# Unused products of TensorE ahead of 64 single waits

### What is the reference?

```python
x = x + _L0_xattn_ref(_layernorm(x), ctx, ctx, ...)         # causal
x = x + _L0_ffn_ref(_layernorm(x), weight)                  # x @ sign(weight).T
x = x + _L1_xattn_ref(_layernorm(x), ctx, ctx, ...)         # causal
x = x + _L1_ffn_ref(_layernorm(x), gate_w, ...)             # 16 experts, 2 per token, and 2 shared ones
x = x + _L2_xattn_ref(ctx, _layernorm(x), mask, ...)        # given mask, layernorm of q, k and v
x = x + _L2_ffn_ref(_layernorm(x), w_gate, w_up, w_down)    # quantised gate, up and down
x = x + _L3_xattn_ref(_layernorm(x), ctx, ctx)              # no mask, no projections
x = x + _L3_ffn_ref(_layernorm(x), qweights, ...)           # below
...
def _L3_ffn_ref(x, qweights, scales, biases, lora_a, lora_b, ln_gamma, ln_beta):
    h = x
    for blk in range(3):
        i0, i1 = (2 * blk, 2 * blk + 1)
        y = _qlora_linear(h, qweights[i0], scales[i0], biases[i0], lora_a[i0], lora_b[i0])
        y = _layernorm(y, ln_gamma[blk], ln_beta[blk])
        y = jax.nn.gelu(y, approximate=False)
        y = _qlora_linear(y, qweights[i1], scales[i1], biases[i1], lora_a[i1], lora_b[i1])
        h = y + h
    return h
```

### What was edited?

A table gives, for each of 64 steps of TensorE, how many products without use stand ahead of the step's wait; together they are 473. Each multiplies a 128x128 bf16 identity with 512 columns of a constant and writes into the PSUM bank that the step has claimed and overwrites right after. Where the claim of the bank stood behind the wait, it now stands ahead of it, so that the bank is free for the products. Nothing else changes; steps that the table doesn't list get no product.

```diff
+IDLE = {
+    "turn_max": {(0, 0, 3): 2, (1, 5, 2): 20, (1, 6, 3): 8, (1, 7, 2): 5, (2, 5, 0): 3, (2, 6, 0): 3, (2, 7,
+        0): 3, (3, 5, 0): 5},
+    "turn": {('l0f', 1): 2, ('l1f', 0): 3, ('l1f', 1): 5, ('l0f', 7): 19, ('l1f', 7): 13, ('l2a', 4): 20,
+        ('l3a', 1): 8, ('l3f', 7): 7},
+    "maxima": {(0, 3, 0): 3, (1, 2, 0): 7, (0, 4, 0): 6, (0, 5, 0): 3},
+    "output": {(0, 5, 0): 8, (3, 0, 3): 3, (3, 6, 0): 8, (3, 7, 0): 8},
+    "tile_up": {0: 9, 9: 4, 18: 7, 38: 2},
+    "project_in": {(1, 7): 16},
+    "tile_turn": {31: 17},
+    "down": {0: 3, 2: 3, 4: 3, 6: 4, 8: 3, 10: 3, 12: 3, 14: 3},
+    "values": {(3, 0, 1): 4, (2, 4, 2): 13, (2, 5, 2): 13, (2, 6, 2): 13, (2, 7, 2): 11, (3, 5, 2): 13, (3, 6,
+        2): 13, (3, 7, 2): 15},
+    "project_out": {(2, 4): 9, (2, 5): 9, (2, 6): 9, (2, 7): 2},
+    "down_turn": {8: 5, 10: 5, 12: 5, 13: 3, 14: 5},
+    "block_turn": {(0, 3): 3, (0, 4): 4, (1, 4): 5, (1, 5): 6, (1, 6): 9, (0, 7): 3, (2, 6): 8, (1, 7): 18,
+        (2, 7): 18},
+}
...
+            def idle(t, step, key):
+
+                for _ in range(IDLE[step].get(key, 0)):
+                    mm(t, ident_b[:, :], diag_s[:, :, :, :].rearrange("p l j t -> p (l j t)"), start=True, stop=True,
+                       skip_group_check=True)
...
                 def turn(p, b):
+                    t = claim(pe, ("xt", p, b))
+                    idle(t, "turn", (p, b))
                     pe.wait_ge(*ln_done.at((p, b, SJ - 1)))
-                    turn_tokens(("xt", p, b), normed_of(p, b))
+                    turn_tokens(("xt", p, b), normed_of(p, b), t)
...
                 def turn_max(L, b, hg):
+                    t = claim(pe, ("t", L, b, hg))
+                    idle(t, "turn_max", (L, b, hg))
                     pe.wait_ge(*max_made.at((L, b, hg)))
-                    t = claim(pe, ("t", L, b, hg))
...
                     t = claim(pe, ("o", L, b, hg))
+                    idle(t, "values", (L, b, hg))
                     wait_all_drained(pe, [("s", L, b, hg, h4) for h4 in range(HPG)])
...
                 def block_turn(n, b):
+                    t = claim(pe, ("yt", n, b))
+                    idle(t, "block_turn", (n, b))
                     pe.wait_ge(*ln_done.at((("y", n), b, SJ - 1)))
-                    turn_tokens(("yt", n, b), y_set(b)[0])
+                    turn_tokens(("yt", n, b), y_set(b)[0], t)
```

More of the change, by code:

```diff
@@ L875, in feature_out, with token_out @@
                 last.then_inc(*tile_filled(key))
-            def token_out(key, weight, act_t):
-                t = claim(pe, key)
+            def token_out(key, weight, act_t, t=None):
+                t = claim(pe, key) if t is None else t
                 for a in range(SJ):
@@ L883, in token_out, with turn_tokens @@
                 last.then_inc(*tile_filled(key))
-            def turn_tokens(key, tok):
-                t = claim(pe, key)
+            def turn_tokens(key, tok, t=None):
+                t = claim(pe, key) if t is None else t
                 for kt in range(KT):
@@ L894, in head, with score_for_max @@
                 return t[0:rows, r, h // 2, h % 2, c0:c0 + n]
-            def score_for_max(L, b, hg, h4):
+            def score_for_max(t, L, b, hg, h4):
                 r, h = side(L, b), hg * HPG + h4
                 key = ("m", L, b, hg, h4)
-                t = claim(pe, key, "m")
                 for j in range(SJ):
@@ L969, in maxima @@
                         pe.wait_ge(*const_ready.at("last"))
+                    t = claim(pe, ("m", L, b, *divmod(h, HPG)), "m")
                     if h == 0:
+                        idle(t, "maxima", (L, b, h))
                         pe.wait_ge(*stacked["k"][side(L, b)].at((L, b, NSPLIT - 1)))
@@ L974, in maxima @@
                             pe.wait_ge(*mask_ready.at((b, 1)))
-                    score_for_max(L, b, *divmod(h, HPG))
+                    score_for_max(t, L, b, *divmod(h, HPG))
                 def turn_max(L, b, hg):
+                    t = claim(pe, ("t", L, b, hg))
+                    idle(t, "turn_max", (L, b, hg))
                     pe.wait_ge(*max_made.at((L, b, hg)))
-                    t = claim(pe, ("t", L, b, hg))
                     for j in range(SJ):
@@ L1005, in output @@
                 def output(L, b, hg):
+                    t = claim(pe, ("ot", L, b, hg))
+                    idle(t, "output", (L, b, hg))
                     wait_drained(pe, ("o", L, b, hg))
-                    t = claim(pe, ("ot", L, b, hg))
                     for a in range(SJ):
@@ L1012, in project_in @@
                 def project_in(L, b):
+                    t = claim(pe, ("op", L, b))
+                    idle(t, "project_in", (L, b))
                     wait_drained(pe, ("ot", L, b, HG - 1))
-                    turn_tokens(("op", L, b), o_tok[:, side(L, b), :, :])
+                    turn_tokens(("op", L, b), o_tok[:, side(L, b), :, :], t)
                 def project_out(L, b):
                     pe.wait_ge(*load["wo"].at(0))
+                    t = claim(pe, ("wo", L, b))
+                    idle(t, "project_out", (L, b))
                     wait_drained(pe, ("op", L, b))
-                    token_out(("wo", L, b), wo[:, L, :, :], o_t[:, :, :])
+                    token_out(("wo", L, b), wo[:, L, :, :], o_t[:, :, :], t)
                 def ffn0(b):
@@ L1075, in tile_turn @@
                 def tile_turn(i):
+                    t = claim(pe, ("gt", i))
+                    idle(t, "tile_turn", i)
                     pe.wait_ge(*x_tile_in[i % RING].at(i))
-                    t = claim(pe, ("gt", i))
                     for kt in range(KT):
@@ L1082, in tile_up @@
                 def tile_up(i):
+                    t = claim(pe, ("gu", i))
+                    idle(t, "tile_up", i)
                     wait_drained(pe, ("gt", i))
                     pe.wait_ge(*w_tile_in[i % RING].at(i))
-                    t = claim(pe, ("gu", i))
                     for n in range(2):
@@ L1133, in down_turn @@
                     a = T % SJ
+                    t = claim(pe, ("ht", T))
+                    idle(t, "down_turn", T)
+                    t = t.bitcast(BF16)
                     pe.wait_ge(*hid_ready.at(T))
-                    t = claim(pe, ("ht", T)).bitcast(BF16)
                     for k in range(INNER // P):
@@ L1144, in down @@
                         pe.wait_ge(*prep.at(("max", 5)))
+                    idle(t, "down", T)
                     wait_drained(pe, ("ht", T))
```

### What did one profiled run look like?

One profiled execution on the slowest core, in us unless ns is written; L12 is line 12 of the kernel. 1 busy time (PEld: TensorE's weight loads), 2 busy tenths in 40 slices (PEclk: granted clock), 3 DMA queues, 4 the chain that ended last, 5 costly groups with the idle time before them and its releaser, 6 DMA issues.

```text
span 1467.2 us, 25075 instructions
## 1 busy us (share of the span) xinstructions
PE 1202.2 (82%) x8608; PEld 852.6 (58%) x8662; DVE 925.6 (63%) x2497; ACT 829.6 (57%) x1554; POOL 540.5 (37%) x1073
## 2 busy tenths in 40 slices
PE   5988989887898979778898977778888777777765
PEld 3666767665776757556676644455555444454453
DVE  2666655655554558666576778958779585865521
ACT  4665555444555435543565655577676766757651
POOL 4222253555433364655433261232333222213231
PEclk8999999999999989998999988989999898977876
DMA  5654422224665343311766542201212111111000
GB/s 158 196 195 128 145 73 58 58 73 123 181 185 157 106 122 87 101 51 47 203 195 184 151 149 71 81 24 39 62 44 80 44 51 31 57 30 43 8 8 15
DMA packets 98204, 139.96 MB, mean 95 GB/s; under 512 B 12320, under 2 KB 79520, under 8 KB 98080
## 3 DMA queue, kind: packets, MB, share of 16 engines
q1 hardware_dynamic: 90048, 105.58, 24.1%
q0 software_dynamic: 8032, 32.78, 7.7%
HBM read 65.43 MB, written 22.54 MB: 60 GB/s over the span
## 4 chain that ended last, share of the span: by engine, by line
PE 46%; DVE 20%; ACT 14%; POOL 9%; issue 8%; DMA 1%; another core or an unknown queue 1%; SPq 0%; ACTq 0%; DVEq 0%; POOLq 0%
PE ps L881 13%; PE ps L999 4%; PE ps L1089 4%; PE ps L924 3%; DVE neg_max L1484 3%; PE ps L903 3%; PE ps L873 3%; DVE bn L1368 3%; PE ps L889 3%; ACT xn L1221 2%; PE ps L1055 2%; ACT q_st L1276 2%; ACT probs L1264 2%; POOL rstd L1770 2%; PE ps L1009 2%
## 5 line engine op out<-in xcount | busy, mean ns | idle before, releaser
L1264 ACT ACTIVATE probs<-ps 128x384 f32<-128x384 f32 (+1 forms) x512 | 274.4, 542 | 232.6 <-PE ps L927 85.2
L1484 DVE TENSOR_REDUCE neg_max<-ps 128x2 f32<-128x512 f32 x256 | 173.6, 682 | 145.1 <-PE ps L903 83.6
L1767 POOL TENSOR_SCALAR var_eps<-mv 128x2 f32<-128x2 f32 x112 | 26.4, 236 | 530.4 <-DVE mv L1371 528.6
L903 PE MATMUL ps<-k_st,q_st 96*128 96x256 bf16 (+1 forms) x1024 | 192.9, 271 | 29.4 <-DMA q_st<-parts 11.0
L1481 DVE TENSOR_REDUCE tri<-ps 128x3 f32<-128x384 f32 x256 | 139.9, 551 | 121.4 <-PE ps L906 105.8
L924 PE MATMUL ps<-q_st,k_st 104*128 104x256 bf16 (+1 forms) x1024 | 193.6, 272 | 8.3 <-ACT probs L1264 4.3
L999 PE MATMUL ps<-probs,v 128*32 128x256 f32 (+1 forms) x2048 | 137.1, 389 | 31.1 <-ACT probs L1264 30.5
L1276 ACT ACTIVATE q_st<-ps 8x1024 bf16<-8x1024 f32 x128 | 130.1, 1016 | 23.3 <-PE ps L981 16.3
L903 PEld LDWEIGHTS ps<-k_st,q_st 96*128 96x128 bf16 x1024 | 102.0, 103 | 65.3 <-issue 19.4
L924 PEld LDWEIGHTS ps<-q_st,k_st 104*128 104x128 bf16 x1024 | 96.2, 103 | 65.6 <-issue 25.7
L999 PEld LDWEIGHTS ps<-probs,v 128*32 128x32 f32 x2048 | 57.9, 115 | 93.6 <-issue 74.1
(11 more groups left out here) (253 smaller groups left out, 2658.7 us busy)
## 6 DMA issues: line engine op xcount, KB each, us to landing
k_st<-parts SPq DMA_DIRECT2D x192, 128.0 KB
q_st<-parts SPq DMA_DIRECT2D x192, 128.0 KB
x_rows<-wo SPq DMA_DIRECT2D x10, 768.0 KB, 6.2
ctx_t<-in_ctx_t SPq DMA_DIRECT2D x16, 256.0 KB, 3.6
ring<-x_rows SPq DMA_DIRECT2D x31, 128.0 KB
y_rows<-ring SPq DMA_DIRECT2D x31, 128.0 KB
xn_t<-x_rows SPq DMA_DIRECT2D x31, 128.0 KB
y_rows<-vec SPq DMA_DIRECT2D x31, 128.0 KB
```

The lines of the kernel that those rows point to most:

```text
L903: last = mm(t[:, c0:c0 + n], head(q_st, r, h, KROWS, j * P, P), head(k_st, r, h, KROWS, 0, n), start=j == 0 or L == 3, stop=L == 3, skip_g ...
L1264: nc.scalar.activation(probs[:, (hg % 2) * HPG + h4, 0:width], tile_of(key)[:, 0:width], ACT.Exp, scale=SCALE).then_inc(*tile_drained(key))
L1484: V.tensor_reduce(neg_max[:, hg, h4, :], tile_of(key).rearrange("p (j t) -> p j t", j=SJ), AX.X, ALU.max, negate=True).then_inc(*tile_drai ...
```

### How long did it take before?

| | before |
|---|---|
| time, median of 3 runs | 1462.51 us (1456.26 to 1462.66) |
| time of the profiled execution | 1468.98 us |
| span in the profile | 1467.2 us |
| mean granted clock of TensorE, share of full speed | 0.906 |
| TensorE busy (products) | 1202.2 us, 82% of the span |
| VectorE, ScalarE, GpSimd busy | 925.6, 829.6, 540.5 us (63%, 57%, 37%) |
| chain that ended last: TensorE, VectorE, ScalarE, GpSimd, issue | 46%, 20%, 14%, 9%, 8% |

### What happened to the run time?

New time over old: 0.959, so faster.

| | before | after |
|---|---|---|
| time, median | 1459.38 us (1454.51 to 1462.66, 4 runs) | 1399.88 us (1397.32 to 1406.12, 4 runs) |
| ratio | | 0.959, 95% interval 0.9557 to 0.9623 |
| time and span of the profiled execution | 1468.98, 1467.2 us | 1406.12, 1404.4 us |
| mean granted clock | 0.906 | 0.971 |

The kernel is 4.1% faster, 59.5 us by the medians. The two profiled executions are 62.8 us apart; both are slower than their kernel's median, by 9.6 us before and 6.2 us after, so what is read from the two traces alone can be off by some microseconds. First the page after: its span, TensorE's busy time, the granted clock in 40 slices and the chain by engine.

A forecast was written before the change was run, and what follows sets the result against it. TensorE, busy for 82% of the span with 46% of the chain, was held back by its 0.906 clock. Near 20 us after 1340 us plus 33 us before it, less 8 us, made 45 us: 1419 us, range 1388 to 1449 us.

The forecast's parts named there:

- the mechanism: At 64 TensorE waits: products keep it running, so the clock stays up behind most; 138 us of full-speed time were lost.
- the price of a product: Each of 473 added products on TensorE: about 0.22 us, near 100 us in all, inside 265 us of idle time.
- the share of the returned clock that shortens the kernel before 1340 us: Before 1340 us: of 109 us of lost clock, 60% of stretches covered, TensorE setting the end in half; 33 us back.
- the half: Before 1340 us: TensorE sets the end in half of the covered slow stretches; with 60% covered, 33 us come back.
- the 20 us behind 1340 us: After 1340 us: five of six slow stretches give about 2.5 us each, the last about 9 us; near 20 us.
- The cost of products that outlast their wait: Over the kernel: products outlasting waits that have become shorter cost perhaps 8 us.
- the strongest way to a slower kernel: Low clock or moved waits: half of 100 us in the path against 35 us won, about 1478 us; slower 0.06.
- the thirteen of the prediction: Ahead of the wait for the probabilities: thirteen products take 2.8 us, within the longest such wait, 3.9 us.

The follow-up runs named there:

- the products of the end alone: Against the kernel before, only the 143 products ahead of 16 waits near the end stay (layer 3's last three sequences' attention, feed-forward blocks); 1438.82 us, ratio 0.9864.

### Why was the prediction right in direction and range, and 19 us too slow?

**The main cause.** The kernel takes 1399.9 us in place of 1459.4 us because products fill the waits and TensorE's granted clock stays at its upper level: in the profiled executions its mean is 0.971 in place of 0.906, which is 41 us of full-speed time lost in place of 138 us. With the same claims and no products the kernel took 1459.2 us, and with the same number of products of 16 columns in place of 512 it took 1460.0 us (the kernel before, run beside them: 1461.1 us), at clocks of 0.903 and 0.908. Neither the order nor the instructions as such do it. At one wait of 4.8 us that the products fill for 4.26 us, the following eight products took 1.89 us; without products, and with the narrow ones, they took 3.62 us.

**Right: the mechanism.** The prediction had the clock fall behind long waits and what follows run at half speed, and products in the waits keep it up. The runs confirm it by the figures just given.

**Right: the price of a product.** The prediction estimated 0.22 us for one at full speed. At a wait in layer 1's attention the trace has 19 of them in 4.26 us, whose starts are (4.26 - 0.38) / 18 = 0.216 us apart, although the record of each alone says 379 ns. The way to the estimate had a gap: half of a slow block's rate, 3.79 us for eight, is 0.24 us for 256 columns at f32, and that 512 columns at bf16 take no longer was not shown beforehand.

**Failed: the share of the returned clock that shortens the kernel before 1340 us.** For that part of the kernel the prediction had 109 us of lost clock. It took 60% of this as returned and TensorE as setting the end in half of that: 33 us, or 25 us after 8 us for products that outlast their waits. The two traces, cut where the same work begins, have 75 us returned, 69%, and that part 51 us shorter. So the half was the term that was too low (51 of 75 us, what the products cost included), and the share was not the same everywhere. Between 100 and 845 us of before 28.5 us came back and 29 us were saved; between 845 and 1270 us 34 us came back and 17 us were saved, the assumed half. The first of these is one pair of executions: measured against the four other kernels that were run without these products, the same work is 17 to 30 us shorter. With the products of layers 0 and 1 and their experts alone the kernel gained 26.7 us (21 to 33 us), more than the net 25 us that the prediction had for everything before 1340 us; with those of layer 2 and the first sequences of layer 3 alone it gained another 11 to 22 us.

A difference between the stages stood in the profile of before: TensorE was busy for 89% and 85% of the two early stages that lost clock, and for 80% of the later one, where VectorE was busy for 75%. That this share is the reason is a reading of these rows; no run varied it. The kernel's average, TensorE with 46% of the chain, hid it.

**Too high: the 20 us behind 1340 us.** The prediction added up what the slow blocks there give back, 20 us of the 29 us of lost clock, and took all of it as saved. The same work before, with the change, and with the products of the end alone:

```profile
1340.00:1467.00 127.00, 85.02 (x445) 58.52 (x443) 44.12 (x112) 63.36 (x101) 33.21 (x62) 0.77 0.02 9
1289.00:1404.00 115.00, 94.37 (x542) 59.98 (x547) 44.44 (x112) 62.86 (x101) 33.39 (x62) 0.94 0.03 10
1323.00:1434.00 111.00, 89.12 (x543) 57.48 (x548) 44.49 (x112) 62.77 (x101) 33.32 (x62) 1.00 0.03 10
```

With the change it took 12 us less. In the profiled execution the clock fell once more near the end, and two blocks of eight products still took 3.01 and 3.78 us. With the products of the end alone the clock (the last but two of the columns) stayed at 1.00, all 29 us of lost clock came back, and 16 us were saved: again about half. Which waits take up the rest was not measured. The two misses partly cancelled, which is luck, and 3 of the 19 us are the kernel before, whose median fell from 1462.5 to 1459.4 us with a fourth run. (From 1462.5 us the predicted 45 us give 1417.5 us and not quite the 1419 us that were forecast.)

**The cost of products that outlast their wait** was put at 8 us in all. It is real, as one place shows. TensorE's timeline with the change, and the awaited work on ScalarE:

```profile
514.89 0.48 PE L929 MATMUL ps<-k_st,q_st 96*128 96x128 bf16 x2 [4.62 <-DMA q_st<-parts]
...
515.80 6.46 PE L893 MATMUL ps<-diag_s,ident_b 128*128 128x512 bf16 x18 [0.22 <-issue]
522.09 0.60 PE L916 MATMUL ps<-ident,xn 128*128 128x128 f32 x4
...
517.13 1.09 ACT L1265 ACTIVATE xn<-x,shift,rstd 128x256 f32<-128x256 f32 x2 [8.34 <-POOL shift L1817]
```

In the kernel before, TensorE waited 4.80 us here for the normed rows of layer 0's feed-forward part. With the change another wait of 4.62 us, for a DMA, ended ahead of it and had no products. The products that follow it ran for 6.46 us, while the rows were there at 517.13 + 1.09 = 518.22 us: so the products held TensorE up for 3.9 us. The prediction had named this as the strongest way to a slower kernel: a wait that has moved, and products that take twice as long at the low clock and stand in the path. At the longest wait for the probabilities, where the table has 15 products and not the thirteen of the prediction, the clock fell as well; the products ran for 4.66 us, and TensorE went on 1.05 us after the probabilities were there (1339.82 + 0.60 = 1340.42 us). The total over 64 waits was not measured. All products that stand on the last chain come to 27 us; how much of that only takes the place of idle time was not measured.

**Over the whole kernel, the returned clock was an upper bound of the gain.** Of the 138 us lost before, 97 us came back, and the profiled execution got 63 us shorter. The Trainium skill, page "TensorE: Matmul & The Clock Gate" (Terms), gives the penalty of low-clock time as that time multiplied by one minus the ratio. For the 276 us of before that is an estimate of 138 us, and the trace agrees with it only as an upper bound.

### What carries over to other kernels?

Weigh the full-speed time that the clock loses by the share in which TensorE sets the pace, stage by stage and not on the average: here a microsecond of returned clock was worth most of one where TensorE was busy for 85% and more of its stage (26.7 us by the medians, for 28 to 38 us returned), and about half of one in the later stages, where it was busy for 80% and less. A wait can be filled with products that nobody reads, if they fill its time (here 512 columns each did, and the same number of products of 16 columns did not) and end before the awaited result. Counts taken from one trace can go stale when an earlier wait moves (at one wait here they held TensorE up for 3.9 us), so look afterwards at which of them stand on the last chain. And a stage's length in one trace is one sample: the same 745 us of work took 733 to 746 us in five executions without the products that concern it.

### What did the runs show that was not expected?

The first 99 us had a lower clock after the change, 0.88 in place of 0.93, and were no longer for it, though TensorE was busy for 76% of them before. The products can't be the reason for the lower clock: it was at 0.51 from 12 to 19 us, where before had 1.00, and the first product stands at 48.4 us. Why the clock fell there stays open.

A filled wait was no guarantee. These are two stretches with the change, near the end:

```profile
1382.00:1384.00 2.00, 0.89 (x6) 0.60 (x5) 0.00 (x0) 1.02 (x2) 0.00 (x0) 1.00 0.00 0
1384.00:1386.00 2.00, 2.00 (x7) 1.36 (x5) 0.00 (x0) 0.00 (x0) 0.00 (x0) 0.56 0.00 0
```

The clock fell there although products had filled 4.05 us of a wait just before, with only 0.58 and 1.11 us idle on the way. In the run with the products of the end alone the same work, the last 111 us, ran at 1.00 throughout. The three other executions of the change had a mean clock of 0.979 to 0.983, against 0.971, and took 1397 to 1400 us, against 1406 us, so the clock differs between executions of one kernel. Why stays open.
